# Regrouping the weighted-sum matmuls of a fused attention kernel: four probability tiles per visit instead of two

### What does this kernel compute?

```python
q, k, v = (proj(Wq, bq), proj(Wk, bk), proj(Wv, bv))      # batch 4, 16 heads of 32, 512 tokens
scores = jnp.einsum('bhqd,bhkd->bhqk', q, k) / math.sqrt(hd)
truth_penalty = jax.nn.sigmoid(truth_gate) * (jnp.linalg.norm(k, axis=-1, keepdims=True) * 0.01)
logp = jax.nn.log_softmax(scores, axis=-1)
entropy = -jnp.sum(jnp.exp(logp) * logp, axis=-1, keepdims=True)
...
mean_score = scores.mean(axis=-1, keepdims=True)
...
smoothness = -jnp.abs(scores[..., 1:] - scores[..., :-1]).mean(axis=-1, keepdims=True)
...
attn = jax.nn.softmax(scores, axis=-1)
out = jnp.einsum('bhqk,bhkd->bhqd', attn, v)
```

### Which lines change?

`weigh` is now called twice in a row in every fourth step (for the tiles m - 4 to m - 1), where it was called once in the steps 3, 4, 6 and 0 of each eight. The first half of `key_stats` goes from step 0 to step 1 of a group and the second from step 1 to step 2.

```diff
-                        if 1 <= G and G + 1 < NG and i < 2:
-                            key_stats(G + 1, range(2 * i, 2 * i + 2))
+                        if 1 <= G and G + 1 < NG and i in (1, 2):
+                            key_stats(G + 1, range(2 * i - 2, 2 * i))
...
                         if m >= 2:
-                            late = m % PAIR
-                            if late == 3 and m < NS:
-                                weigh(m - 3)
-                            elif late in (0, 4, 6):
+                            if m % 4 == 0:
+                                weigh(m - 4)
                                 weigh(m - 2)
```

### What did one profiled run look like?

The page is one execution under the profiler, slowest core; times in us unless marked ns, Lnnn a source line. Parts: engine busy times, 40 slices in busy tenths (PEclk is TensorE's granted clock), DMA queues, the critical chain, the costliest instruction groups (busy, mean ns, idle before and its releaser), DMA issues. The chain is left out here.

```text
span 1605.2 us, 20485 instructions
## 1 busy us (share of the span) xinstructions
PE 1484.2 (92%) x6816; PEld 1028.3 (64%) x6816; DVE 1055.9 (66%) x2012; ACT 783.0 (49%) x1680; POOL 481.7 (30%) x522
## 2 busy tenths in 40 slices
PE   3589999999999999979999997899999969999998
PEld 3355455555555554348888886677777747888886
DVE  5288888888888888324545545678787864545444
ACT  2068888788777778531121212555555531211210
POOL 0166767666666330200101103323332330101010
PEclk9769999999999999989999998999999989999999
DMA  6866687667666452044000001100000005000000
GB/s 231 93 108 100 111 142 120 110 116 136 111 101 106 61 67 33 27 177 144 1 1 0 1 1 42 37 1 1 1 1 0 1 1 242 22 6 27 1 27 27
DMA packets 64407, 101.70 MB, mean 63 GB/s; under 512 B 5524, under 2 KB 26780, under 8 KB 64304
## 3 DMA queue, kind: packets, MB, share of 16 engines
q1 hardware_dynamic: 64304, 100.40, 30.7%
HBM read 48.59 MB, written 13.63 MB: 39 GB/s over the span
## 5 line engine op out<-in xcount | busy, mean ns | idle before, releaser
L1133 PE MATMUL bank<-ffn_nH,ffn_wf 128*128 128x512 f32 x768 | 301.7, 393 | 13.1 <-DMA ffn_wf<-ffn_q 13.1
L1133 PE MATMUL bank<-ffn_nL,ffn_wf 128*128 128x512 f32 x768 | 301.1, 392 | 0.0
L1192 ACT ACTIVATE ffn_h<-bank,col 128x512 f32<-128x512 f32 x96 | 66.2, 690 | 409.5 <-PE bank L1133 409.5
L1223 DVE SCALAR_TENSOR_TENSOR ffn_h<-bank,col,ffn_h 128x512 f32<-128x512 f32 x96 | 72.1, 751 | 273.2 <-PE bank L1133 273.2
L784 ACT ACTIVATE att_PT<-bank,coef 128x512 f32<-128x512 f32 x256 | 174.7, 684 | 70.9 <-PE bank L599 69.5
L1080 POOL TENSOR_TENSOR X<-X,ffn_N 128x512 f32<-128x512 f32 x28 | 35.4, 1289 | 561.5 <-DVE ffn_N L1213 561.5
L909 DVE SCALAR_TENSOR_TENSOR att_E<-bank,att_nmax,att_E 128x512 f32<-128x512 f32 x256 | 189.7, 741 | 3.3 <-ACT att_E L742 2.8
L742 ACT ACTIVATE att_E<-bank,att_nmax 128x512 f32<-128x512 f32 x256 | 175.2, 685 | 25.7 <-DVE att_nmax L865 25.6
L865 DVE TENSOR_REDUCE att_nmax<-bank 128x1 f32<-128x512 f32 x256 | 174.4, 682 | 7.0 <-PE bank L574 6.8
L584 PE MATMUL bank<-att_Ds,att_Qs 96*128 96x512 f32 x256 | 172.1, 672 | 6.8 <-DVE att_Ab L904 3.4
L1133 PEld LDWEIGHTS bank<-ffn_nH,ffn_wf 128*128 128x128 f32 x768 | 145.8, 190 | 44.2 <-DMA ffn_wf<-ffn_q 13.8
(11 more groups left out here) (166 smaller groups left out, 2915.9 us busy)
## 6 DMA issues: line engine op xcount, KB each, us to landing
ffn_wf<-ffn_q SPq DMA_DIRECT2D x24, 768.0 KB, 11.8
att_Ds<-att_tmp SPq DMA_DIRECT2D x48, 256.0 KB, 5.9
att_Ks<-att_tmp SPq DMA_DIRECT2D x48, 256.0 KB, 5.8
att_Qs<-att_tmp SPq DMA_DIRECT2D x48, 256.0 KB, 10.2
ffn_q<-wreg SPq DMA_DIRECT2D x36, 256.0 KB, 10.4
X<-x SPq DMA_DIRECT2D x8, 1024.0 KB, 6.8
out<-X SPq DMA_DIRECT2D x16, 256.0 KB, 2.0
wreg<-w_gate SPq DMA_DIRECT2D x12, 256.0 KB, 2.9
```

Of the source, the lines that this page charges most:

```text
L1133: mm = pe.matmul(bank[2 * j + i % 2][:, :], w[:, k, :], part[:, k, :], start=(k == 0 and part is ph["nH"]), stop=(k == KT - 1 and part is ...
```

### What were the times without the change?

| | before |
|---|---|
| time, median of 3 runs | 1605.0 us (1600.9 to 1606.09) |
| the profiled execution's own time | 1606.77 us |
| its span | 1605.2 us |
| TensorE busy in the span | 1484.2 us (92%) |
| VectorE busy | 1055.9 us (66%) |
| ScalarE busy | 783.0 us (49%) |
| 32-column matmuls with values (L615) | 512 records, mean 608 ns |
| 32-column matmuls with ones (L621) | 512 records, mean 608 ns |
| full matmuls: differences (L584), scores (L574), probabilities (L599) | 256 records each, mean 672, 424 and 419 ns |

### What happened to the run time?

New time over old: 1.0047, so close to no change.

| | before | changed |
|---|---|---|
| median time | 1606.09 us (1600.9 to 1608.07, 5 runs) | 1613.17 us (1607.44 to 1615.46, 5 runs) |
| ratio to before, 95% interval | | 1.0047 [1.0027, 1.0067] |
| profiled execution, its span | 1606.77 us, 1605.2 us | 1607.44 us, 1605.9 us |

A forecast was written before the change was run, and what follows sets the result against it. The prediction took TensorE to set the pace in the attention, but not by much. From 1605 us it took 12 for fewer visits and added 6 of waits: 1599 us, 8 times in 10 between 1590 and 1611.

The forecast's parts named there:

- TensorE sets the pace in the attention: In 50 us of the middle of the attention, TensorE is busy 49.02 us, VectorE 43.10 and ScalarE 41.68.
- A turn of TensorE to the 32-column strips and back: Weighted sum: each visit costs 0.17 to 0.19 us beyond its work; 128 visits become 64, saving 11 to 12 us.
- The new waits: Three light steps between visits: TensorE waits for VectorE and ScalarE, 0.3 to 0.5 us more per group, 5 to 8 in all.
- The strongest way to the other side: Three light stretches per group stall 0.67 us each, 32 us against 12 saved; about 1613 us; slower by over 0.3%: 0.20.
- The key sums move by one step: The small key sums in the attention only move by one step, which adds or removes nothing.

### Why was the prediction wrong?

It forecast 1599 us, with 1590 to 1611, and faster as the likeliest. The kernel came out at 1613.17 us, 0.47% slower. The main cause: with the strip matmuls gathered in every fourth step, the three light steps between (a step is one score tile, and 16 steps are a group) are shorter on TensorE than VectorE's work for them. TensorE, which sets the end, waits for VectorE's absolute sum before it may refill the one difference bank, or for its entropy product before it may refill a score bank. With VectorE's two operations made half as wide the changed kernel fell by 30.6 us. The waits and what follows from them cost 26 to 30 us, against some 20 saved.

- **TensorE sets the pace in the attention, and VectorE is not far behind.** Right. In 200 us of the steady part TensorE was busy 199.1 and VectorE 171.8 us before, and 196.9 and 171.2 after.
- **A turn of TensorE to the 32-column strips and back costs 0.17 to 0.19 us, so 64 fewer save 11 to 12 us.** The mechanism was right, the size too small. With the same rhythm of work but 128 visits the kernel took 1635.06 us, 19 to 22 us over the changed one, 0.30 to 0.34 us a visit. The prediction counted the entry and the last strip pass; it left out that the full matmul right behind a visit is 0.10 to 0.11 us slower (a projection takes 1.13 us where it otherwise takes 1.02). The Trainium skill, TensorEngine Tiling (Array Packing), Key Properties, says that changing the tiling mode, not just the tile, drains TensorE. This trace agrees: strip passes that follow each other start 0.43 us apart, and the last before a full-width matmul takes 0.54.
- **The new waits give back half, 5 to 8 us, 0.3 to 0.5 a group.** This is the step that failed. When the absolute sums and the entropy product read half of their columns, the changed kernel fell by 38.4 us, to 1574.78, and the kernel before by 10.3 us at its medians, to 1597.13. The difference, 28 us at the medians and 30 by the ratios, is what the new rhythm loses to late engines; about 1.8 us a group, four to five times the estimate. It is a rough figure: some 5 us of it are a DMA wait that only the lighter kernel before has, and in four of the 16 groups the lighter changed kernel still waits, by about as much in all. The other way to it agrees: 19 to 22 us saved and 7 us lost leave 26 to 29. In the profiled execution 2.2 us of the loss were two stretches at a lower granted clock (0.76 in the first), which followed a late step each; with the lighter sums there were none.
- **The strongest way to the other side was that each light stretch stalls by 0.67 us, 32 us in all less what the heavy steps win back: about 1613 us.** It was given as the less likely course. The place is right: three steps of the 16 in a group are late, the last light ones before a visit, by 0.4 to 1.0 us each when set against the lighter kernel. That the time of 1613 us agrees is in part luck. It needs about 12 of the 32 us won back, so about 20 us of waits in the end against 12 saved; measured were 26 to 30 against about 20. Both terms were short by much the same, and that cancels.
- **Why it was underrated.** The prediction took TensorE's waits from single idle entries and their column, where the kernel before shows under 1 us a group. That column does not count while the matmul ahead is entered as busy: where a wait stood as 0.24 us, the probability matmul came 0.48 us late. And it weighed engines by their mean share. Step by step, TensorE needs some 1.5 us for a light step, while VectorE needs its maximum (about 0.6 us from start to start), the entropy product (0.67) and, in every second, the absolute sum (0.67), and there its side work: an exponent mask for 0.56 us ahead of step 7, the normalizing of a finished pair for 0.69 us ahead of step 11. It works in program order, so the sum comes behind the mask and the next maximum. In two groups late in the attention, where no mask is left to make, step 7 took 1.86 us in place of 2.4, and the changed kernel took 36.6 us a group against 37.0 before: there the change gained. This is read from the trace and was not tested by taking the mask away. The loss lies in the early groups, 7.1 us in four of them, where TensorE has no output projections to make and its light steps are the lightest. With one difference bank TensorE can't run ahead through three such steps. That VectorE can't make up for it in the idle time of the heavy step (the one with the visit), since its next input is not there yet, is argued and was not tested.
- **Which engine.** With VectorE alone lighter the changed kernel took 1582.61 us, with ScalarE alone 1605.99: 30.6 and 7.2 us less. Of VectorE's two operations it is not known which weighs more, and the 7.2 us of ScalarE's were not found in the steps of the trace.
- **The key sums move by one step and cost nothing.** Not contradicted, not settled. With the regrouping alone the kernel was 0.29% slower (0.12 to 0.47), with both 0.47% (0.27 to 0.67), and the steady groups took 36.85 us in either.

### What carries over to other kernels?

Gathering work of one kind on the limiting engine saves its switching, but it also makes its load uneven; before doing so, compare the engines' work step by step in the stretch that becomes light, not by their shares, and count how many steps the buffers let the limiting engine run ahead. Here it was one, and a follower busy for 86% of the time (171.8 of 200 us) still held it in three steps of sixteen. Look at the follower's side work too: in the two groups without the exponent mask the same change gained. When TensorE shows little idle time, compare the starts of equal matmuls in both traces rather than the wait column; and to learn whether a loss is one of waits, make the suspected engine lighter in both kernels and see if the order of the two turns.

### What did the runs show of the hardware?

- A change from full-width matmuls to 32-column strips and back costs TensorE about 0.31 us at a granted clock of 1.00: 0.09 at the entry, 0.11 on the last strip pass, and 0.11 in the full matmul that follows (a projection 1.13 for 1.02 us). Run against run it is 0.30 to 0.34 us. The prediction did not have the cost in the matmul behind.
- The profile may enter a wait of TensorE at half of its effect (0.24 us where the matmuls behind came 0.48 late), as the matmul ahead of it is still counted busy.
